# A mixture-of-experts layer with attention: ScalarE's copies of the expert weights put second in each step of the tile loop

### What does this kernel compute?

```python
xn = _layernorm(x)
# attention: Q, K, V of xn; mask where col <= row + 1; softmax; out @ wo + bo
t = _rmsnorm(xn, norm_scale)
g = t @ gate_w.T + gate_b
vals, idx = jax.lax.top_k(g, 4)
w = softmax(vals)                                  # combine[token, expert]
h1 = einsum('th,efh->tef', t, w1) + b1
glu = minimum(h1[..., ::2], 7.0); lin = clip(h1[..., 1::2], -7.0, 7.0)
h = glu * sigmoid(1.702 * glu) * (lin + 1.0)
ffn = einsum('tef,ehf->th', h * combine[:, :, None], w2) + combine @ b2
out = x + attention + ffn
```

### Which lines change?

In the list of a step, ScalarE's weight copies `tile_W(n + W_AHEAD)` move from the last place, behind the results `tile_E(n)`, to the second, behind the activation function `tile_S(n + HW_AHEAD)`. The pair that they belong to and all semaphores stay as they are. The one-time waits ahead of the first copy move with it.

```diff
             for n in range(-T_AHEAD, PAIRS):
                 if is_pair(n + HW_AHEAD):
                     tile_S(n + HW_AHEAD)
+                if n == -W_AHEAD:
+
+                    act.wait_ge(planned, PLAN)
+                    act.wait_ge(addressed, addresses_made(BATCHES - 1, 1))
+                if is_pair(n + W_AHEAD):
+                    tile_W(n + W_AHEAD)
                 if is_pair(n + T_AHEAD):
                     tile_X(n + T_AHEAD)
                 if is_pair(n):
                     tile_E(n)
-                if n == -W_AHEAD:
-
-                    act.wait_ge(planned, PLAN)
-                    act.wait_ge(addressed, addresses_made(BATCHES - 1, 1))
-                if is_pair(n + W_AHEAD):
-                    tile_W(n + W_AHEAD)
                 if n >= 0 and n % NP in (1, 3) and n + NP < PAIRS:
                     load_experts(n % NP // 2, n // NP + 1)
```

More of the change, by code:

```diff
@@ L908, in _ @@
                     tile_S(n + HW_AHEAD)
[L909 to L912, removed]
                 if n == -W_AHEAD:
@@ L918, in _ @@
                     tile_W(n + W_AHEAD)
+                if is_pair(n + T_AHEAD):
+                    tile_X(n + T_AHEAD)
+                if is_pair(n):
+                    tile_E(n)
                 if n >= 0 and n % NP in (1, 3) and n + NP < PAIRS:
```

### Where does the old version spend its time?

The page is one execution under the profiler, slowest core; times in us unless marked ns, Lnnn a source line. Parts: engine busy times, 40 slices in busy tenths (PEclk is TensorE's granted clock), DMA queues, the critical chain, the costliest instruction groups (busy, mean ns, idle before and its releaser), DMA issues. The chain is left out here.

```text
span 483.4 us, 9076 instructions
## 1 busy us (share of the span) xinstructions
PE 333.2 (69%) x2213; PEld 277.5 (57%) x2213; DVE 283.9 (59%) x1064; ACT 253.4 (52%) x657; POOL 252.7 (52%) x283
## 2 busy tenths in 40 slices
PE   3648636766655666657665566659989998999963
PEld 2537515655555555546555555544865875875852
DVE  5885684356666655535655544451586575686574
ACT  1676347355666655574566665555534543544430
POOL 3067777777777776000277077771000477777700
PEclk9565757599999999985999999998999999999995
DMA  6999974445444444321345344341000112111430
GB/s 183 424 401 406 357 200 142 126 121 158 135 145 141 140 146 137 88 77 56 99 140 145 103 134 131 100 109 38 1 1 0 28 50 56 51 55 53 117 99 22
DMA packets 72356, 61.83 MB, mean 128 GB/s; under 512 B 9169, under 2 KB 62834, under 8 KB 72050
## 3 DMA queue, kind: packets, MB, share of 16 engines
q1 hardware_dynamic: 61810, 43.42, 27.9%
q0 software_dynamic: 8192, 16.79, 11.7%
q10 hardware_dynamic: 2304, 1.05, 0.8%
HBM read 27.61 MB, written 33.62 MB: 127 GB/s over the span
## 5 line engine op out<-in xcount | busy, mean ns | idle before, releaser
L697 PE MATMUL big<-prob,probT 128*128 128x128 f32 x640 | 96.8, 297 | 93.7 <-issue 77.8
L441 POOL DMA_INDIRECT slots<-tt,pos x128 | 125.8, 983 | 60.1 <-issue 37.2
L697 PEld LDWEIGHTS big<-prob,probT 128*128 128x128 f32 x640 | 83.1, 203 | 107.8 <-issue 96.4
L460 POOL DMA_INDIRECT tt<-ys,back x64 | 61.4, 959 | 126.4 <-issue 113.8
L1329 DVE TENSOR_SCALAR prob<-big,b_s 128x128 f32<-128x128 f32 x160 | 55.4, 346 | 112.0 <-PE big L697 112.0
L875 ACT ACTIVATE prob<-big,bias_s 128x256 f32<-128x256 f32 x80 | 37.9, 475 | 96.4 <-PE big L687 96.3
L460 POOL DMA_INDIRECT fetched_s<-ys,back x64 | 61.1, 955 | 19.5 <-issue 18.6
L893 ACT COPY probT<-w_s 128x256 f32 x160 | 57.0, 407 | 0.0
L1331 DVE TENSOR_SCALAR prob<-big,b_s 128x128 f32<-128x128 f32 x160 | 54.7, 342 | 0.1
L706 PE MATMUL mid<-w_s,probT 128*128 x320 | 51.4, 286 | 1.4 <-DVE probT L1339 1.4
L706 PEld LDWEIGHTS mid<-w_s,probT 128*128 128x128 f32 x320 | 44.6, 202 | 1.6 <-issue 1.6
(11 more groups left out here) (198 smaller groups left out, 469.0 us busy)
## 6 DMA issues: line engine op xcount, KB each, us to landing
ys<-fetched_s SPq DMA_DIRECT2D x4, 2560.0 KB, 24.5
xg<-slots SPq DMA_DIRECT2D x160, 64.0 KB
ys<-ye SPq DMA_DIRECT2D x40, 256.0 KB
w_s<-w SPq DMA_DIRECT2D x1, 4096.0 KB
xs<-x SPq DMA_DIRECT2D x4, 512.0 KB, 4.8
w_s<-w SPq DMA_DIRECT2D x1, 2048.0 KB
slots<-tt,pos POOLq DMA_INDIRECT x128, 4.6
out<-xs SPq DMA_DIRECT2D x8, 256.0 KB, 2.5
```

The lines of the kernel that those rows point to most:

```text
L441: pool.indirect_dma_start(slots, bass.IndirectOffsetOnAxis(pos[:, n:n + 1], 0), tt[:, n // K, :], None).then_inc(scattered[h], 16)
L460: pool.indirect_dma_start(fetched_row(4 * i + j), None, ys, bass.IndirectOffsetOnAxis(back[:, n:n + 1], 0))\
L697: last = pe.matmul(big[:, n % 2, at:at + P], wx[:, n % 2, i, P * w:P * w + P], xgT[:, n % 2, P * i:P * i + P], start=True, stop=True)
```

### How fast was the old version?

| | before |
|---|---|
| time, median of 3 runs | 487.82 us (484.46 to 488.65) |
| the profiled execution | 485.17 us |
| its span | 483.4 us |
| PE busy | 333.2 us (69%) |
| DVE busy | 283.9 us (59%) |
| ACT busy | 253.4 us (52%) |
| POOL busy | 252.7 us (52%) |

### Did it help?

Change in run time: -12.9%.

| | before | after |
|---|---|---|
| time, median | 488.0 us (484.46 to 488.65) | 424.5 us (423.19 to 425.28) |
| span of the profiled execution | 483.4 us | 422.5 us |
| first and last result evicted in the loop | 88.9 and 325.8 us | 85.6 and 265.5 us |
| last result of the loop to the end of the span | 157.6 us | 157.0 us |

The ratio is 0.8709 (95% interval 0.8662 to 0.8756), four runs of each. Nearly all of the gain lies in the loop of tiles: its last eviction comes 60.3 us earlier, of 60.9 us between the two spans. The attention behind it only moves.

What follows compares the result with a forecast made beforehand. No engine full, a ring of waits bounds the loop. Pair 40 at about 200 us, 39 steps at 2.15 us and about 4 us end it near 288, against 326; 487.8 - 40 gives about 447 us, range 433 to 465.

Steps and rivals of the forecast that it cites:

- The ring: Loop of tiles: 2.92 us a step, about 1.80 TensorE, 0.27 until copies start, 0.71 copies, two handovers; the change opens it.
- The attention behind the loop only shifts: Behind the loop: the attention is TensorE's and should move earlier with the loop's end, 487.8 - 40, about 447 us.
- The feared collision: Earlier attention meets GpSimd-paced gathering of results; VectorE's sums lose more than the loop gains: about 495 us; slower 0.02.
- The step that is left: Loop after the change: only the engines' own work remains, with handovers 2.1 to 2.2 us a step, 2.15 used.
- in-order handovers: Loop steps: passing work among three nearly full engines, busy 1.83, 1.83 and 1.74 us, should leave 2.1 to 2.2 us.
- the gate's exponentials: Loop from pair 40 on: about 4 us added to 39 steps at 2.15 us.
- The wait for scattered rows: Loop's first half: scatter ends near 192 us, pairs near 50 need its last group; pair 40 no earlier than about 200.
- a few us more at best: Early loop steps: the extra gain expected there, beyond the loop ending 38 us earlier.

### Why the forecast of the way was right and that of the size was wrong

**The ring (right, and the main cause).** The forecast said that the step of 2.92 us was a ring: TensorE's 1.80 us of products and transposes, then ScalarE's eviction of the result, then 0.71 us of weight copies, then the next product. Moving the copies ahead of the evictions took both out of it. The runs show this. With the old order kept but a third buffer for the copied weights, so that they could be made one step earlier, the kernel took 422.7 us and a late step 1.82 us, like the change itself (424.5 us, 1.82 us). With the copies moved only ahead of the results and still behind the eviction of the transposed rows, the kernel took 451.9 us and a step 2.55 us, the sum of that shorter ring. The measured gain of 63.5 us, from 488.0 to 424.5 us, is this ring, opened.

**The attention behind the loop only shifts (right).** From the last result of the loop to the end of the span were 157.6 us before and 157.0 us after. The feared collision of the earlier attention with the gathering of results, priced at 495 us, did not come. Rows of the two kernels for TensorE's first product of the attention, before and then after (first and last start):

```profile
L549 PE MATMUL big<-xnT,wqkv_s x32: 592/592/1061, 326.4 to 437.7; 128*128 128x512 f32 x32
```

```profile
L549 PE MATMUL big<-xnT,wqkv_s x32: 592/592/1220, 266.1 to 376.8; 128*128 128x512 f32 x32
```

The last of the 32 products comes 111.3 us behind the first in one and 110.7 us in the other.

**The step that is left (wrong, too large).** The forecast read TensorE's busy 1.83 us, VectorE's 1.83 us and ScalarE's 1.74 us a step, and then added 0.3 us for "in-order handovers" that no row showed: 2.15 us. Measured were 1.82 us in the mean, of which TensorE was busy 1.75 us (19.21 of 20 us between 240 and 260 us), so that only 0.07 us a step was left for handovers. Over 39 steps the term was 12.9 us too large. From pair 40 to the end of the loop the forecast had 88 us (200 to 288 us); measured were 77.4 us (188.1 to 265.5 us), 10.6 us less. The difference between the 12.9 and the 10.6 us went the other way: the forecast had 4 us for the gate's exponentials, but 39 steps of 1.82 us are 71.0 us and leave 6.4 us, most of it in the two steps behind the exponentials, which took 5.54 and 3.19 us.

**The wait for scattered rows (right in kind, placed too late).** The forecast held pair 40 until about 200 us, since results wait for stores that stand behind loads of rows nine pairs ahead, and pairs near 50 need the last group of the scatter. That chain exists: after the change results waited 25.4 us for the count of stored tiles, and with the rows taken from a place that needs no scatter the loop ended 20.0 us earlier and the kernel took 405.1 us. But the result of pair 40 stands behind the loads up to pair 49 only, and the first pair to need the last group was 51, whose loads began at about 193 us. So the result of pair 40 was evicted at 188.11 us, 11.9 us ahead of the forecast; before the change it was evicted at 208.69 us. In ScalarE's timelines, before and then after, this result and the table load for the exponentials behind it, which marks step 40, and after the change the next two results:

```profile
208.69 0.37 ACT L899 COPY ye<-mid 128x256 f32<-128x256 f32 x1
...
209.69 1.28 ACT L923 ACT_TABLE_LOAD   x1
```

```profile
188.11 0.37 ACT L899 COPY ye<-mid 128x256 f32<-128x256 f32 x1 [1.05 <-SPq L357]
188.50 1.28 ACT L923 ACT_TABLE_LOAD   x1
...
193.65 0.36 ACT L899 COPY ye<-mid 128x256 f32<-128x256 f32 x1
...
196.84 0.37 ACT L899 COPY ye<-mid 128x256 f32<-128x256 f32 x1 [0.38 <-PE mid L706]
```

**The sum.** The two terms, 11.9 and 10.6 us, are the 22.5 us by which the loop ended ahead of the forecast (265.5 against 288 us), and so the time fell to 424.5 us instead of 447 us, outside the range of 433 to 465 us. Seen from the kernel before, 20.6 us of the loop's 60.3 us were won up to pair 40, where rows are short and where the forecast had 8 us and "a few us more at best", and 39.7 us behind it.

### What carries over to other kernels?

When a step takes longer than any engine is busy in it, follow one buffer around: the work that stands between two products of TensorE is what counts, and work that depends on nothing recent should not stand behind work that waits for the step just ended. Either its place in the list or one more buffer opens the ring; both gave the same time here. Once a ring is open, forecast the step from the busiest engine's own time, without an allowance for handovers that no row shows, and then look for the wait that comes up next, here the scattered rows.

### What did the runs show of the hardware?

The waits that the faster loop runs into cost more than their length, as TensorE's clock falls in them. Windows of the kernel after, around the exponentials:

```profile
186.00:189.00 3.00, 2.87 (x23) 2.41 (x22) 2.62 (x10) 1.93 (x6) 2.39 (x3) 1.00 0.55 165
189.00:192.00 3.00, 0.00 (x0) 0.00 (x0) 0.37 (x2) 2.97 (x4) 1.99 (x3) 0.79 0.48 143
192.00:195.00 3.00, 1.53 (x7) 1.56 (x8) 0.42 (x1) 2.91 (x9) 0.00 (x0) 0.50 0.20 58
195.00:198.00 3.00, 3.00 (x18) 3.00 (x18) 1.65 (x6) 1.64 (x5) 0.00 (x0) 0.57 0.67 185
198.00:201.00 3.00, 2.82 (x23) 2.28 (x21) 2.55 (x10) 2.48 (x8) 0.00 (x0) 1.00 0.62 176
```

TensorE ran at 1.00 of its clock, then did nothing in 189 to 192 us, and came back at 0.50, which is 1.2 of 2.4 GHz: the eight records of a first product took 2.05 us there and 1.06 to 1.13 us at full clock. The Trainium skill ("TensorE: Matmul & The Clock Gate", "Part 1: The HAM clock gate") says that the default state is throttled and that activity releases the throttle. The trace agrees: 0.50 after the idle stretch, and 1.00 again from 198 us, after work had resumed. The kernel before met this as well, behind its own stop for the exponentials:

```profile
215.31 2.05 PE L697 MATMUL big<-prob,probT 128*128 128x128 f32 x8 [3.74 <-ACT prob L875]
...
219.75 2.04 PE L697 MATMUL big<-prob,probT 128*128 128x128 f32 x8 [1.12 <-issue]
...
224.19 2.04 PE L697 MATMUL big<-prob,probT 128*128 128x128 f32 x8 [1.12 <-issue]
```

```profile
219.00:224.00 5.00, 3.32 (x14) 3.06 (x14) 2.07 (x8) 2.33 (x9) 0.00 (x0) 0.50 0.15 41
```

The first products of three steps started 4.44 us apart instead of 2.92, at a granted clock of 0.50 between 219 and 224 us.
